# The reload of the residual image, issued behind the last C rows of the scans

## What was changed

The two transfers that reload the image leave the loop over the loads of C rows and stand behind it, with the same wait for the last softplus. Five loads (64 to 68: the four of level 2 and the one of level 3) are now ahead of them in SyncE's order; the last of these waits until unit 71 has been weighed.

```diff
                         elif j == 2 * N_STATE - 1:
                             sp.wait_ge(*c_out(64))
-                        elif j == 4 * N_STATE - 1:
-                            sp.wait_ge(*sp_pool(20))
-                            for two in range(2):
-                                sp.dma_start(T[:, 2 * two:2 * two + 2, :], t["x"][b].rearrange("(j p two) l -> two p j l", p=P, two=2)[two])\
-                                    .then_inc(x_in.sem, 16)
+                    sp.wait_ge(*sp_pool(20))
+                    for two in range(2):
+                        sp.dma_start(T[:, 2 * two:2 * two + 2, :], t["x"][b].rearrange("(j p two) l -> two p j l", p=P, two=2)[two]).then_inc(x_in.sem, 16)
                     sp.wait_ge(*gated(4))
                     sp.dma_start(WPROJ, t["proj"]).then_inc(proj_in.sem, 16)
```

## The program it belongs to

```python
def _ssm(x, xw, dtw, dtb, Al, Dv, g, be):
    ...
    def step(h, inp):
        da, dbx, c = inp
        h = h * da + dbx
        return (h, jnp.einsum('bdn,bn->bd', h, c))
    ...
    y = ys.transpose(1, 0, 2) + xt * Dv
    return _layernorm(y, g, be)
...
out = out1 * jax.nn.silu(z)
return _conv1x1(out, out_w, out_b)
...
x = x + _L0_conv_ref(_gn(x), ...)
```

## Where the time went without the edit

| what | us |
|---|---|
| median of 3 runs (6161.47 to 6164.64) | 6162.77 |
| the profiled execution's own time | 6162.12 |
| its span in the profile | 6160.4 |
| TensorE busy | 5492.5 (89%) |
| VectorE busy | 4428.3 (72%) |
| GpSimd busy | 3159.0 (51%) |
| ScalarE busy | 2533.9 (41%) |
| median from issue to landing, C row of 512 KB | 3.6 |
| median from issue to landing, 1024 KB of the image | 7.9 |

### One profiled run, no edit

The page is one execution under the profiler, slowest core; times in us unless marked ns, Lnnn a source line. Parts: engine busy times, 40 slices in busy tenths (PEclk is TensorE's granted clock), DMA queues, the critical chain, the costliest instruction groups (busy, mean ns, idle before and its releaser), DMA issues. The chain is left out here.

```text
span 6160.4 us, 51990 instructions
## 1 busy us (share of the span) xinstructions
PE 5492.5 (89%) x17792; PEld 2535.4 (41%) x17792; DVE 4428.3 (72%) x5786; ACT 2533.9 (41%) x3400; POOL 3159.0 (51%) x1524
## 2 busy tenths in 40 slices
PE   8889997899978998789987899878998789988899
PEld 4343443434434344343433444334443344433444
DVE  5976669766696666966579665796757967589574
ACT  3533345333453334533344343543435434254342
POOL 3854438444384544835348353573536735267352
PEclk9999999999999999999999999999999999999999
DMA  4410024100241003400034000340003300133001
GB/s 167 144 53 0 28 94 146 45 0 28 101 147 38 1 28 114 154 18 1 28 121 150 14 1 28 128 147 11 1 33 132 138 11 1 41 133 132 7 1 41
DMA packets 101762, 401.14 MB, mean 65 GB/s; under 512 B 11464, under 2 KB 12512, under 8 KB 96864
## 3 DMA queue, kind: packets, MB, share of 16 engines
q1 hardware_dynamic: 101440, 397.20, 18.2%
HBM read 379.16 MB, written 17.99 MB: 64 GB/s over the span
## 5 line engine op out<-in xcount | busy, mean ns | idle before, releaser
L1691 POOL TENSOR_TENSOR arena<-arena 128x1024 f32<-128x1024 f32 x512 | 1205.7, 2359 | 1080.8 <-DVE arena L1393 923.2
L1731 POOL TENSOR_TENSOR arena<-arena 128x1024 f32<-128x1024 f32 x448 | 1079.1, 2409 | 1155.7 <-ACT arena L1310 1100.8
L1393 DVE TENSOR_TENSOR_SCAN arena<-arena,ps 128x512 f32<-128x512 f32 x1024 | 1267.1, 1237 | 0.2
L733 PE MATMUL ps<-arena,ident 128*128 128x512 f32 x2048 | 983.3, 599 | 18.2 <-POOL arena L1691 18.2
L1123 ACT ACTIVATE arena<-arena,vecs 128x1024 f32<-128x1024 f32 x512 | 587.1, 1147 | 625.2 <-DVE arena L1393 621.9
L1310 ACT ACTIVATE arena<-ps 128x1024 f32<-128x1024 f32 x512 | 519.4, 1024 | 666.0 <-PE ps L920 648.1
L1550 DVE TENSOR_REDUCE maxima<-ps 128x1 f32<-128x1024 f32 x512 | 607.5, 1220 | 245.3 <-PE ps L897 240.7
L708 PE MATMUL ps<-scans,sel 96*128 96x512 bf16 x1024 | 368.5, 389 | 327.6 <-DVE arena L1393 324.3
L918 PE MATMUL ps<-qk_parts 128*128 128x512 f32 x2048 | 622.4, 426 | 24.9 <-DVE arena L1563 14.8
L1373 DVE TENSOR_TENSOR ps<-arena,ps 128x512 f32<-128x512 f32 x768 | 516.2, 672 | 18.3 <-PE ps L708 16.8
L930 PE MATMUL ps<-arena 128*64 128x512 f32 x2048 | 522.3, 611 | 0.0
(11 more groups left out here) (170 smaller groups left out, 7643.7 us busy)
## 6 DMA issues: line engine op xcount, KB each, us to landing
arena<-c_rows SPq DMA_DIRECT2D x552, 512.0 KB, 3.6
arena<-in_x SPq DMA_DIRECT2D x34, 1024.0 KB, 7.9
arena<-in_fc SPq DMA_DIRECT2D x8, 2048.0 KB, 13.3
out<-arena SPq DMA_DIRECT2D x32, 512.0 KB, 2.7
arena<-in_proj SPq DMA_DIRECT2D x9, 1024.0 KB, 4.8
scans<-in_c SPq DMA_DIRECT2D x8, 1024.0 KB, 5.4
arena<-in_c SPq DMA_DIRECT2D x8, 1024.0 KB, 9.3
scans<-in_fc SPq DMA_DIRECT2D x1, 4096.0 KB, 18.9
```

The costliest lines, as they stand in the source:

```text
L733: mm = pe.matmul(out, ident[:], HC[:, u % 3, BANK * k:BANK * k + BANK], start=False, stop=n == N_STATE - 1)
L1393: ins = nc.vector.tensor_tensor_scan(h[:, cs][:, w], DECAY[:, u % 2, cs][:, w], ring(t)[:, w], start, ALU.mult, ALU.add)
L1691: ins = nc.gpsimd.tensor_tensor(HC[:, u % 3, :], H[:, u % 3, :], CB[:, j % 3, :], ALU.mult)
L1731: nc.gpsimd.tensor_tensor(sums, PR[:, 0, :] if kt == 1 else sums, PR[:, i % 4, :], ALU.add).then_inc(den_pool.sem, 1)
```

## Expected

VectorE was taken to set the pace at the step from level 1 to level 2; removing 5.7 us of its idling in each of eight images gives 46 us less, minus a little: 6118 us, 8 in 10 between 6109 and 6130.

## On the chip

New time over old: 0.9922, so faster.

| kernel | median us | runs |
|---|---|---|
| before | 6162.12 (6161.31 to 6164.64) | 4 |
| after | 6116.33 (6107.81 to 6118.69) | 4 |

The ratio of the runs is 0.9922, 95% interval 0.9905 to 0.994; by the medians it is 45.8 us less (6162.12 - 6116.33), a ratio of 0.9926. The profiled executions have spans of 6160.4 and 6116.8 us, 43.6 us apart.

What follows compares the result with a forecast made beforehand.

Steps and rivals of the forecast that it cites:

- GpSimd waits 5.5 us per image: At level 2's start, GpSimd waits for the first C row behind the reload: 44.2 us over eight images.
- VectorE idles 5.7 us for it: Per image at level 2's start: 1.1 us for GpSimd, 4.0 for broadcast B rows, 0.6 for ScalarE.
- The forecast of 46 us: Gain over eight images at 5.7 us each, less a little where the layer norm's first centring meets the scans sooner.
- VectorE's 4.0 us of waiting for B rows: At level 2's start, TensorE issues the broadcast B rows in order behind sums that wait for GpSimd.
- let VectorE run on for a while: At level 2's start, H and the ring let VectorE run on for three units before it idles.
- the row would leave at 323.1 us and land in time: Level 2's first C row, taking 3.6 us, lands near 327 us, before GpSimd would start at 330.1 us.
- the reload would leave around 355 us and its first user come about 415: Reload starts after unit 71 is weighed; the residual addition uses it first, leaving some 60 us for a 10.8 us transfer.
- The way to a slower time: Residual addition waits the late reload's whole 10.8 us: 41 us more, 6204 us; chance of slower 0.02.
- the norms' in-order work takes the gain back: ScalarE's or TensorE's in-order norm work cancels the whole gain; called likelier than the late reload; within 0.2% given 0.05.

## Afterwards

### Why the prediction was right

Some words first. A C row is the row by which GpSimd multiplies the states of a unit; a B row is the row that TensorE broadcasts and VectorE needs for a unit's drive. Level 2 is the second of the three resolutions that are scanned. "The stretch" is the time from the first scan of level 2 to the first layer norm behind it, as a mean over the eight images.

**The main cause.** The first C row of level 2 stood behind the 2 MB reload of the image on the same queue. GpSimd waited 5.5 us for it in each of the eight images, and VectorE, which sets the pace there, lost 6.07 us. With that one row put in front of the reload and the reload left at its old time (325 us of the first image, 286 GB/s beside the old 298), the kernel took 6113.08 us, as little as the changed kernel's 6116.33, and the stretch went from 22.94 to 16.87 us, its value in the changed kernel. So it is the row's place in the queue, not the traffic beside the scans and not how late the reload comes. In the first image before, the reload's two transfers landed at about 331.7 and 334.2 us, and the row behind them at 335.5, 9.7 us after its issue at 325.85; 3.6 us are usual. The Trainium skill's page "DMA: Bandwidth & Descriptors", section "Queues, rings and completion order", says that each DMA engine takes the descriptors of one ring in order. The trace agrees: the three landed in the order of their issue. No run gave the row a queue of its own, so what that would have done stays open.

**The forecast said that GpSimd waits 5.5 us per image and that VectorE idles 5.7 us for it: the size was near, the reason incomplete.** The forecast of 46 us was eight times 5.7, added up from VectorE's idle times in the first image. The stretch lost 6.07 us per image in the mean and 6.13 in the first; most of the other 0.4 us is that VectorE's instructions overlap by some 0.08 us when they follow each other (before, the scans from 328.10 us take 2.41, and the next drive starts at 330.43), and each of its four waits loses that overlap. Eight times 6.07 are 48.5 us. That the medians lie 45.8 us apart, 0.2 from the forecast, is in part luck: in the profiled executions 4.0 us were gained and 9.0 lost outside the stretch.

The forecast also put VectorE's 4.0 us of waiting for B rows down to TensorE's order of issue alone. With TensorE kept busy by work of no use in the stall, and the row as late as ever, the stretch fell from 22.94 to 20.33 us and the time to 6140.81: 2.6 of the 6.07 us were TensorE's return at 1.2 GHz. It had idled 4.8 us and then ran at a mean of 0.54 of its clock, so that the B row came 5.28 us after the first sum instead of 2.68. The forecast escaped this because it read idle times of the trace, in which the slow clock is contained. The Trainium skill's page "TensorE: Matmul & The Clock Gate", section "HAM oscillation — how this bites in real kernels", tells of the same pattern, a wait for a transfer after which the next matmuls start cold; the trace agrees, by that 0.54.

**The forecast said that the buffers (three units of states in H, four rows in PSUM) let VectorE run on for a while: right, and it can be sized.** In the first images, GpSimd's wait less VectorE's loss, with TensorE's slow return taken out of the loss, is about the same in four kernels (16.87 us is the stretch without a wait, 2.68 us the way from TensorE's first sum of level 2 to the next B row at full clock):

| first image of | GpSimd's wait | stretch over 16.87 | TensorE, first sum to B row, over 2.68 | hidden |
|---|---|---|---|---|
| the kernel before | 5.51 | 6.13 | 2.60 | 1.98 |
| before, TensorE kept busy in the stall | 5.59 | 3.47 | 0 | 2.12 |
| half the reload ahead of the row, half behind all rows | 3.04 | 2.62 | 1.69 | 2.11 |
| the reload done twice ahead of the row | 14.81 | 14.24 | 1.53 | 2.10 |

About 2 us are hidden, and all beyond them is paid in full. It is why half the reload in front of the row costs the stretch only 0.9 us per image (its time of 6117.73 us profits from early last norms as well), and the reload done twice costs 60 us more than once (6221.93). No run changed the number of buffers: that it is they that hide the 2 us is read from the order of the instructions and not shown by a run.

**The forecast said that the row would leave at 323.1 us and land in time: right.** It left at 323.91 us, in an execution whose first image reaches level 2 0.75 us later, and landed 3.3 us after; GpSimd's multiplication started at 331.39 us, released by the scan. The wait for the last softplus that also stood ahead of the row was harmless: put back alone, it left the time at 6115.7 us.

**The forecast said that the reload would leave around 355 us and its first user come about 415: right.** It left at 356.22 us, had landed by about 367, and was first wanted at 413.90. The way to a slower time, a residual that waits for the reload, had some 47 us of room.

**The forecast feared that the norms' in-order work takes the gain back: it did not.** From the first norm to the end of the scans every image takes 54.31 or 54.32 us before and after.

### What to carry to other kernels

Order the transfers of one queue by when they are wanted, not by when their space comes free: a bulk load with tens of microseconds of room goes behind the small row that is wanted at once, and here one row put ahead was enough. In these kernels a late operand cost the wait less what was hidden, 2 us, plus the slow return of TensorE, which had idled meanwhile; so look at the granted clock behind a stall before pricing it. Sum up the idle times of the pacing engine over the whole stall, not the wait for the transfer: they contain both, and came out 0.4 us short of the 6.13 us lost here.

### What the runs showed of the hardware that was not expected

TensorE's slow return made up 2.6 of the 6.07 us of this stall. After 4.8 us of idling it ran near 1.2 GHz until 343 us; after a wait of 2.33 us in the first image with half the reload ahead, its sums took 1.69 us more than at full clock as well, while in the images behind it, after waits of 1.9 to 2.2 us, the B row came after the same 2.68 us as at full clock. The kernel before shows the effect within itself: in its second and third images the B row came 4.78 and 4.22 us after the first sum instead of 5.28, and the stretch was 22.31 and 21.71 us instead of 23.0 to 23.4.

Taking 1024 KB out of the row's way shortened GpSimd's wait by 2.8 us (5.5 - 2.8); a full second reload, which waited for the first to land, added 9.4 us.

Half-clock stretches also move about where the change does nothing. The way from the gate to the next image's load takes 332.7 to 333.1 us in most images and 336.3 or 336.4 in one image before (the second) and two after (the first and the fourth). Two stretches of the changed kernel at the same place of that way, in the second image and in the fourth:

```profile
1231.00:1243.00 12.00, 10.52 (x31) 4.33 (x30) 8.77 (x9) 1.19 (x2) 0.00 (x0) 1.00 0.00 0
2743.00:2755.00 12.00, 10.70 (x21) 4.54 (x22) 6.97 (x6) 0.60 (x1) 0.00 (x0) 0.72 0.00 0
```

The longer image had a mean clock of 0.72 there, the other 1.00. What shifts these stretches was not tried. One such image more makes 3.5 of the 9.0 us that the program gave up outside the scans; where the others went was not followed. Whether such stretches also set the runs of the changed kernel 11 us apart (6107.81 to 6118.69) is not shown; against this, the per-image stretch at the change is steady to 0.01 us.
